# Slice attention that sums normalised rows and projects the sums, with the edge epilogue moved in and batched

### What does this kernel compute?

```python
# graph attention, after the edges: msg = feat[src] * a, a = e / s[dst]
out = segment_sum(msg, dst).reshape(N, 256) + gat_bias
x = x + h_in + leaky_relu(out, 0.01)
# slice attention, 8 heads of 64, 64 slices a head, on layernorm(x)
fx_mid = (xn @ W_fx + b_fx) per head;  x_mid = (xn @ W_x + b_x) per head
slice_weights = softmax((x_mid @ W_slice + b_slice) / temp)
slice_token = einsum('bhnc,bhng->bhgc', fx_mid, slice_weights) / (slice_weights.sum(n) + 1e-5)
q, k, v = slice_token @ W_q, W_k, W_v
out_slice = softmax(q @ k.T / 8) @ v
x = x + (einsum('bhgc,bhng->bhnc', out_slice, slice_weights) merged) @ W_out + b_out
# then the message graph part: layernorm(x), 50000 edges, a gated update; then 8 experts, top 2
```

### Which lines change?

The epilogue of `gat_edges` moves into the start of `slice_attention`, where each of its four operations covers five tiles at once, mixed with the statistics of the tiles. `acc` becomes a part of `large`. Two of the background batches go from `slice_attention` to `front`. In the pipeline over tiles the projection with `w_fx` and the addition of `b_fx` are gone: PE sums the normalised rows themselves (257 columns, the last one of ones, for each of four pairs of heads), and the sums are projected with `w_fx` once, in the chain for the slices. Rows are normalised by ACT. The last loop is written out and reads `soft_t` without a copy; it takes the statistics for `message_tables` as it goes.

```diff
-SENT_BY_SCORES, SENT_BY_SLICES, SENT_BY_MESSAGES = (0, 12), (12, 26), (26, EC // SEND)
+SENT_BY_SCORES, SENT_BY_SLICES, SENT_BY_MESSAGES = (0, 14), (14, 26), (26, EC // SEND)
...
-        acc = sb("acc", [P, NT * W])
+        acc = k.attended
...
-                acc3 = acc[:].rearrange("p (i c) -> p i c", c=W)
...
-                for i in range(NT):
-                    a, xsl, y = acc3[:, i, 0:D], k.xs[:, bass.ts(i, D)], top[:, i % 2, :]
-                    step(nc.vector.tensor_tensor(
-                        a.rearrange("p (h d) -> p h d", d=HD), a.rearrange("p (h d) -> p h d", d=HD),
-                        den3[:, i, :].unsqueeze(2).to_broadcast([P, H1, HD]), ALU.mult))
-                    step(nc.vector.tensor_tensor(a, a, bias[:], ALU.add))
-                    step(nc.vector.scalar_tensor_tensor(out=y, in0=a, scalar=0.01, in1=a, op0=ALU.mult, op1=ALU.max))
-                    step(nc.vector.tensor_tensor(xsl, xsl, y, ALU.add))
...
-        soft, fx = sb("soft", [P, 4, SI]), sb("fx", [P, 4, PAIRS, PD + 1])
+        gat_bias, den = sb("gat_bias", [P, D]), sb("den", [P, NT * H1])
+        lifted = sb("lifted", [P, 2, U, D])
+        mv = sb("mv", [P, 5, NT])
+        xn, xt = sb("xn", [P, 4, D + 1]), sb("xt", [P, 4, D])
+        soft = sb("soft", [P, 4, SI])
...
+                sums = k.attended.rearrange("p (i c) -> p i c", c=W)
+                den3 = den[:].rearrange("p (i h) -> p i h", h=H1)
+                step(nc.vector.tensor_scalar(den3, sums[:, :, D:], 1e-30, None, ALU.max))
+                step(nc.vector.reciprocal(den[:], den[:]))
+
+                def divide_sums(g):
+                    a = sums[:, g * U:(g + 1) * U, 0:D].rearrange("p i (h d) -> p i h d", d=HD)
+                    nc.vector.tensor_tensor(a, a, den3[:, g * U:(g + 1) * U, :].unsqueeze(3).to_broadcast([P, U, H1, HD]),
+                                            ALU.mult).then_inc(S["divided"], 1)
+
+                def add_bias(g):
+                    a = sums[:, g * U:(g + 1) * U, 0:D]
+                    dve.wait_ge(S["divided"], g + 1)
+                    nc.vector.tensor_tensor(a, a, gat_bias[:].unsqueeze(1).to_broadcast([P, U, D]),
+                                            ALU.add).then_inc(S["biased"], 1)
+
+                def rectify(g):
+                    a = sums[:, g * U:(g + 1) * U, 0:D]
+                    dve.wait_ge(S["biased"], g + 1)
+                    nc.vector.scalar_tensor_tensor(out=lifted[:, g % 2], in0=a, scalar=0.01, in1=a, op0=ALU.mult,
+                                                   op1=ALU.max).then_inc(S["rectified"], 1)
+
+                def add_attended(g):
+                    xsl = k.xs[:, g * U * D:(g + 1) * U * D].rearrange("p (i d) -> p i d", d=D)
+                    dve.wait_ge(S["rectified"], g + 1)
+                    nc.vector.tensor_tensor(xsl, xsl, lifted[:, g % 2], ALU.add).then_inc(S["attended"], 1)
+
+                def count_tiles(g):
+                    dve.wait_ge(S["attended"], g + 1)
+                    for i in range(g * U, (g + 1) * U):
+                        last = nc.vector.bn_stats(k.stats[:, bass.ts(i, 6)], k.xs[:, bass.ts(i, D)])
+                    last.then_inc(S["counted"], 1)
+
+                divide_sums(0)
+                dve.wait_ge(S["bias_loaded"], 16)
+                for g in range(GROUPS):
+                    if g < GROUPS - 1:
+                        divide_sums(g + 1)
+                    add_bias(g)
+                    if g:
+                        add_attended(g - 1)
+                    rectify(g)
...
+                    if g:
+                        count_tiles(g - 1)
+                add_attended(GROUPS - 1)
+                dve.wait_ge(S["copied"], 3)
...
                 last.then_inc(S["w_ready"], 1)
...
+                count_tiles(GROUPS - 1)
+                dve.wait_ge(S["counted"], GROUPS)
+                emit_moments(k, dve, k.stats, mv, S["stats_ready"], S["sqrt_ready"], step)
+                nc.vector.scalar_tensor_tensor(out=mv[:, 2, :], in0=mv[:, 0, :], scalar=-1.0, in1=mv[:, 4, :],
+                                               op0=ALU.mult, op1=ALU.mult).then_inc(S["scaled"], 1)
                 dve.wait_ge(S["bias_in"], 16)
...
-                def norm_row(i, o):
-                    if not isinstance(i, int) or i >= 4:
-                        dve.wait_ge(S["turned"], i - 3)
-                    nc.vector.tensor_scalar(xn[:, o, :], k.xs[:, bass.ts(i, D)], mv[:, 0, bass.ds(i, 1)],
-                                            mv[:, 4, bass.ds(i, 1)], ALU.subtract, ALU.mult).then_inc(S["normed"], 1)
                 def raise_scores(i, o):
-                    s3, bank = soft[:, o, :].rearrange("p (h g) -> p h g", g=SD), 2 + o % 2 * 4
+                    s3 = soft[:, o, :].rearrange("p (h g) -> p h g", g=SD)
                     dve.wait_ge(S["product"], i + 1)
 
                     if not isinstance(i, int) or i >= 4:
                         dve.wait_ge(S["tokens"], i - 3)
-                    nc.vector.tensor_tensor(soft[:, o, :], k.ps[:, bank + 1, :], b_sl[:], ALU.add).then_inc(S["peaked"], 1)
-                    nc.vector.tensor_tensor(fx[:, o, :, 0:PD],
-                                            k.ps[:, bank, :].rearrange("p (a b) -> p a b", b=PD),
-                                            b_fx[:].rearrange("p (a b) -> p a b", b=PD), ALU.add).then_inc(S["scored"], 1)
...
-                staggered(dve, [(norm_row, 0), (divide, 3), (raise_scores, 2)])
+                staggered(dve, [(divide, 3), (raise_scores, 2)])
...
+                step(nc.vector.tensor_tensor(agg[:], k.ps[:, 4:8, 0:D + 1],
+                                             norm[:].unsqueeze(2).to_broadcast([PD, PAIRS, D + 1]), ALU.mult))
+
+                dve.wait_ge(S["mid_pe"], 1)
+                step(nc.vector.tensor_copy(agg_t[:, 0].rearrange("p r n -> p (r n)"), k.ps[:, 0, :]))
+                dve.wait_ge(S["mid_pe"], 2)
+                for a, b in HALVES:
+                    last = nc.vector.tensor_copy(token_t[a:b, :, a:b], k.ps[a:b, 3, :].rearrange(
+                        "p (r c) -> p r c", c=PD)[:, :, a:b])
...
+                for i in range(NT):
+                    xsl = k.xs[:, bass.ts(i, D)]
+                    dve.wait_ge(S["result"], i + 1)
+                    nc.vector.tensor_tensor(xsl, xsl, k.ps[:, i % 4, 0:D], ALU.add).then_inc(S["added"], 1)
+                    if i:
+                        last = k.xs[:, bass.ts(i - 1, D)]
+                        dve.wait_ge(S["whole"], i)
+                        nc.vector.bn_stats(k.stats[:, bass.ts(i - 1, 6)], last).then_inc(S["counted"], 1)
+                    dve.wait_ge(S["added"], i + 1)
+                    nc.vector.tensor_tensor(xsl, xsl, b_out[:], ALU.add).then_inc(S["whole"], 1)
+                dve.wait_ge(S["whole"], NT)
+                nc.vector.bn_stats(k.stats[:, bass.ts(NT - 1, 6)], k.xs[:, bass.ts(NT - 1, D)]).then_inc(S["counted"], 1)
+                dve.wait_ge(S["counted"], GROUPS + NT)
 
...
+                def norm_row(i, o):
+
+                    if not isinstance(i, int) or i >= 4:
+                        act.wait_ge(S["tokens"], i - 3)
+                    nc.scalar.activation(xn[:, o, 0:D], k.xs[:, bass.ts(i, D)], ACT.Identity, bias=mv[:, 2, bass.ds(i, 1)],
+                                         scale=mv[:, 4, bass.ds(i, 1)]).then_inc(S["normed"], 1)
...
-                staggered(act, [(keep_turned, 4), (copy_turned, 0), (exponents, 2)])
+                staggered(act, [(exponents, 2), (norm_row, 0), (copy_turned, 0), (keep_turned, 3)])
...
-                    bank = 2 + o % 2 * 4
                     pe.wait_ge(S["turned_copied"], i + 1)
 
                     if not isinstance(i, int) or i >= 2:
-                        pe.wait_ge(S["scored"], i - 1)
-                    for b, w in ((bank, w_fx), (bank + 1, w_sl)):
-                        for c in range(KC):
-                            last = nc.tensor.matmul(k.ps[:, b, :], xt[:, o, bass.ts(c, P)], w[:, c, :],
-                                                    start=c == 0, stop=c == KC - 1)
+                        pe.wait_ge(S["raised"], i - 1)
+                    for c in range(KC):
+                        last = nc.tensor.matmul(k.ps[:, 2 + o % 2, :], xt[:, o, bass.ts(c, P)], w_sl[:, c, :],
+                                                start=c == 0, stop=c == KC - 1)
                     last.then_inc(S["product"], 1)
...
-                        last = nc.tensor.matmul(k.ps[:, 4 + r // 2, bass.ts(r % 2, PD + 1)], soft[:, o, bass.ts(r, PD)],
-                                                fx[:, o, r, :], start=False, stop=False, skip_group_check=True)
+                        last = nc.tensor.matmul(k.ps[:, 4 + r, 0:D + 1], soft[:, o, bass.ts(r, PD)], xn[:, o, :],
+                                                start=isinstance(i, int) and i == 0,
```

(148 more changed lines are left out.)

80 lines of the change are left out of this document (30 added, 50 removed).

### What did one profiled run look like?

How to read it: one execution, slowest core, us unless ns; L and a number is a source line. 1 busy time by engine, 2 the same in 40 slices (tenths; PEclk the granted TensorE clock), 3 DMA queues, 4 the chain that set the end, 5 groups by cost and what they waited for, 6 DMA issues and landing times. The chain is left out here.

```text
span 2468.9 us, 50159 instructions
## 1 busy us (share of the span) xinstructions
PE 1822.0 (74%) x10697; PEld 1382.9 (56%) x10698; DVE 1739.3 (70%) x4095; ACT 556.9 (23%) x983; POOL 1428.8 (58%) x1496
## 2 busy tenths in 40 slices
PE   3939823888888883498727888888885999158993
PEld 2418722655555562265613666666663676158993
DVE  6988893777777777688335676777766566776664
ACT  1200000111111110122101333333331222116662
POOL 0057776777777772577763777777774110307881
PEclk8969965888888886599769999999998999568997
DMA  3102203444444442100001444334434000332225
GB/s 106 40 14 105 75 1 103 110 110 111 109 110 109 111 108 30 39 1 1 1 11 58 107 107 105 104 105 105 105 105 82 1 0 0 99 111 78 85 85 185
DMA packets 218842, 186.94 MB, mean 76 GB/s; under 512 B 152970, under 2 KB 182924, under 8 KB 218510
## 3 DMA queue, kind: packets, MB, share of 16 engines
q0 software_dynamic: 58624, 126.32, 18.4%
q1 hardware_dynamic: 157000, 56.55, 9.2%
q10 hardware_dynamic: 3142, 3.20, 0.4%
HBM read 160.22 MB, written 25.70 MB: 75 GB/s over the span
## 5 line engine op out<-in xcount | busy, mean ns | idle before, releaser
L1573 POOL DMA_INDIRECT p_rows<-tab_msg_rows,p_rec x416 | 397.6, 956 | 162.3 <-issue 125.8
L913 POOL DMA_INDIRECT p_rows<-tab_gat_rows,p_rec x416 | 409.3, 984 | 139.9 <-issue 125.2
L177 POOL DMA_INDIRECT tab_rec_src<-p_pair,p_place x392 | 405.7, 1035 | 137.8 <-issue 114.8
L1104 PE MATMUL banks<-p_msg,p_hot 128*128 128x264 f32 x832 | 315.9, 526 | 6.1 <-DVE p_acc L980 6.1
L1705 PE MATMUL banks<-large,p_hot_t 128*128 x832 | 210.1, 396 | 91.2 <-DVE p_msg L1613 82.1
L1624 DVE TENSOR_TENSOR large<-large,banks 128x257 f32 x416 | 173.8, 418 | 137.7 <-issue 114.3
L1705 PEld LDWEIGHTS banks<-large,p_hot_t 128*128 128x128 f32 x832 | 151.6, 192 | 148.8 <-issue 132.2
L1104 PEld LDWEIGHTS banks<-p_msg,p_hot 128*128 128x128 f32 x832 | 182.4, 248 | 93.1 <-DVE p_acc L980 59.1
L1715 PE MATMUL banks<-p_msg,p_hot 128*128 128x257 f32 x832 | 200.2, 383 | 4.1 <-DVE large L1624 4.1
L980 DVE TENSOR_TENSOR p_acc<-p_acc,banks 128x264 f32 x416 | 177.7, 427 | 32.3 <-issue 5.3
L1094 PEld LDWEIGHTS banks<-el_er,p_hot_t 128*128 128x128 f32 x832 | 107.4, 201 | 123.8 <-issue 123.4
(11 more groups left out here) (467 smaller groups left out, 3864.3 us busy)
## 6 DMA issues: line engine op xcount, KB each, us to landing
p_low<-tab_low_rows SPq DMA_DIRECT2D x14, 896.0 KB
p_rec<-tab_rec_gat SPq DMA_DIRECT2D x416, 9.0 KB
p_rows<-tab_gat_rows,p_rec POOLq DMA_INDIRECT x416, 2.8
p_rec<-tab_rec_src SPq DMA_DIRECT2D x416, 1.0 KB
p_rows<-tab_msg_rows,p_rec POOLq DMA_INDIRECT x416, 2.7
tab_rec_src<-p_pair,p_place POOLq DMA_INDIRECT x392
p_w_l<-in_e_w SPq DMA_DIRECT2D x8, 512.0 KB, 8.8
p_w<-in_e_w SPq DMA_DIRECT2D x8, 512.0 KB
```

Source lines behind the costliest of these rows:

```text
L177: nc.gpsimd.indirect_dma_start(table[0:EP, :], bass.IndirectOffsetOnAxis(ap=place[:, s, j:j + 1], axis=0), pair[:, s, j, :], None).then_in ...
L913: nc.gpsimd.indirect_dma_start(rows[:, s, :], None, t["gat_rows"][:, :], bass.IndirectOffsetOnAxis(ap=rec[:, s, 0:1], axis=0)).then_inc(ro ...
L1104: nc.tensor.matmul(k.ps[:, 4 + n, 0:W], hot[:, c * BATCH + n, :], msg[:, c, n, :], start=True, stop=True).then_inc(multiplied, 1)
L1573: nc.gpsimd.indirect_dma_start(rows[:, s, :], None, t["msg_rows"][:, :], bass.IndirectOffsetOnAxis(ap=rec[:, s, 0:1], axis=0)).then_inc(ro ...
```

### What were the times without the change?

| what | before |
|---|---|
| time, median of three | 2477.31 us |
| time of the profiled execution | 2470.59 us |
| its span | 2468.9 us |
| busy share of the span | PE 74%, DVE 70%, POOL 58%, ACT 23% |
| mean granted TensorE clock | 0.855 of full speed |
| `gat_edges`, last sum added by DVE | 957.7 us |
| epilogue on DVE | 957.7 to 1005.4 us |
| `slice_attention`, first operation on POOL | 1006.8 us |
| first row normalised there / last softmax product | 1032.1 / 1165.0 us |
| first result added to `xs` | 1200.3 us |
| first matmul of `message_tables` | 1293.3 us |

### What happened to the run time?

Faster: a run takes 0.87% less time than it did.

The changed kernel takes 2455.45 us (median of four, 2452.53 to 2456.27) against 2475.85 of the kernel before on the same chip: ratio 0.9913, 95% interval 0.9894 to 0.9931, so 20.4 us less. Its profiled execution took 2452.53 us, its span 2450.8.

What follows compares the result with a forecast made beforehand. The prediction took POOL to bound `front` and, after the change, the row work to bound the slice stage. Terms +37 - 50 - 9 = -22 us gave 2455 us, range 2430 to 2485, with faster at 0.77.

Steps and rivals of the forecast that it cites:

- +37 for `front`: In `front`, two more background batches of 18.6 us each add 37 us to the time.
- -50 for the slice stage: At the end of `slice_attention`, the next stage starts near 1231 us, 50 us earlier, before the front's 37 is added.
- -9 for the statistics: In the stage after the slice stage, its own 8.65 us of statistics are lost.
- the chain for the slices: Between tile loop and last loop in the slice stage, the chain gets 4 us longer, to 36 us.
- Two batches in the front are paid in full: In `front`, where POOL was last, two more batches cost 2 x 18.6 = 37 us, all on the path.
- The row work sets the end of the slice stage: In the slice stage, POOL is done near 1186 us, could end it at 1195; row work ends at 1229.
- The tile loop gets slower although TensorE has less to do: In the slice stage's tile loop, a chain across DVE, ACT and PE takes 5.4 us a tile against 4.93.
- The prediction's own best case: In the tile loop, waits overlap better, at 4.4 us a tile, and the kernel takes 2430 us.
- The small terms: In the slice stage: epilogue with statistics 41 us instead of 58, chain for the slices 36, last loop 43 instead of 49.
- The rival, half the TensorE clock: In the tile loop, idling PE halves its clock: about 8 us a tile, 65 more, near 2520; slower overall 0.11.

### Why was the prediction right?

**The time.** 2455 us was forecast, 2455.45 measured, by a sum of +37 for `front`, -50 for the slice stage and -9 for the statistics. The traces show +41, -51 (the next stage begins at 1271.1 instead of 1280.8, in spite of the 41) and -8. What carried the result is the move of the epilogue: with the epilogue moved and batched alone, and everything else as before, the kernel took 2443.89 us, 32 us less than its 2475.98. In the kernel before, POOL's 14 batches of edge sends began behind the epilogue, at 1007.5 us, and DVE sat idle for 31.5 us at the end of the stage until POOL was done; with the epilogue moved in, it runs beside the sends, and they began at 961.6. The rest of the change gave some 11 us back.

That the forecast was met to half a microsecond is luck. In the row work the tile loop ended some 4 us later than forecast and the chain for the slices was 4 us shorter; `front` was 4 us dearer; and the kernel before ran at 2475.85 beside the change, 1.5 us under the 2477.31 that the forecast started from. The measured gain is 20.4 us, 18.1 in the traces, against 22 forecast.

**Two batches in the front are paid in full.** Forecast 37, measured 41: the batches took 18.55 us each, the sends before them 1.8 us more, and the end of the stage 2.3 more. With the batches put back, the changed kernel took 2440.38 us: moving them costs 15 us net by the medians, 11 by the ratios to the kernel before (0.9913 and 0.987). The forecast's own figures spoke against the move: with two batches more (37 us) POOL would have been done near 1223 and the stage could have ended near 1232, where the row work ended it anyway at 1231. It added the 37 and did not ask what they bought. In the kernel before, the same split of the batches alone made the time 5.7 us longer: it shortened DVE's wait from 31.5 to 1.3 us and `front` grew by 40.5. With the normalisation put first on ACT, the place of the two batches hardly matters: 2439.07 us with them in `front`, 2437.60 with them in the slice stage.

**The row work sets the end of the slice stage.** Right: POOL's last send was at 1249.3 and the row work ended at 1269.9. But the margin was mis-sized. Forecast was an end by POOL's work 34 us ahead of the row work's; measured, POOL was idle for 20.8 us, of which 9.3 pass between its last send and the next stage also where POOL is last. I had put 12 batches at 226 us, the pace of the kernel before; they took 248 (1002.1 to 1250.3). While DVE ran the epilogue, 20 sends took 1.75 us each instead of 0.96, which is 16 of the 22 us. With a shorter row work POOL soon is the limit: with the normalisation put first and the two batches back in the stage, DVE idled 39.9 us, and the time was only 2.8 us under that with the batches back alone.

**The tile loop gets slower although TensorE has less to do.** Forecast 5.4 us a tile against 4.93, measured 5.54, and the chain is the forecast one: scores on DVE, exponential and normalisation on ACT, then turning and projecting on PE. Its terms as forecast, 2.0, 0.7, 0.4 and 2.2, add up to 5.3, not 5.4. In a tile of the changed kernel (from 1121.59 us) they took 2.17, 0.54, 0.63 and 2.20. So the normalisation was mis-sized: I took 0.4 us, as on DVE (0.41); on ACT the operation takes 0.586. The Trainium skill, ScalarE: Activation LUTs, section What ACT_TABLE_LOAD costs, gives 186 ns and 0.833 ns a column, and about 93 ns for each scale or bias read from a tile; by that page 256 columns with both take an estimated 585 ns, and the trace agrees. PE lost some 1.7 us of projection a tile (the 48.8 us of its row would give 1.95, but they hold the start of the loop at a lower clock), was left with 4.2 us of work, and waited about 1.3 us in every tile for ACT. With the normalisation issued ahead of the exponential the 25 tiles took 124.4 us instead of 140.7, so the order on ACT is shown to be the cause. The prediction's own best case, 4.4 us a tile if the waits overlap better, was not reached: with that order it stopped at 4.98 over the 25 tiles, as before the change (124.2 us). By the waits, the sums now hold the four places of `xn` until three tiles later, and ACT waits for a place; that step is read from the trace and not tested by a run.

**The small terms.** The epilogue with statistics took 40.0 us (41 forecast), and the first row was normalised at 1044.6, or 1003.4 once the 41.2 of the front are taken off (1003 forecast). Before, epilogue and statistics took 58 us; of the 18 us won, batching is only about 5, since done tile by tile at the same place they took 45.2. The chain for the slices was forecast 4 us longer and came out 1.1 shorter from the last softmax product to the first row result. In part that is because the products for q and k took 0.22 us each, not the 0.43 of the trace before; the twelve products that project the sums took 4.2 us together. The last loop took 42.9 (43 forecast).

**The clock.** The rival, half the TensorE clock through the loop once PE idles in every tile, did not come: the granted clock was 1.00, the 2.4 GHz level, from 1090 to 1185 us, with PE busy 73.0 of 95 us. It did rise later than before. From 1045 to 1055 us it was 0.50, the 1.2 GHz level, with PE busy 5.3 of 10 us, and it reached 1.00 only at about 1066, 15 us behind the first score; before the change it was 1.00 from the first score on (1040), with PE busy 7 of the 7 us from 1037. At 5.54 us a tile from the start the stretch from first score to last product would have been near 137 us instead of 140.7, so I estimate this at 4 us. Windows of the changed kernel (stretch, length, busy us of PE, PEld, DVE, ACT, POOL with counts, clock, DMA share, GB/s):

```profile
1045.00:1090.00 45.00, 32.21 (x104) 17.91 (x104) 24.39 (x40) 14.79 (x29) 33.91 (x38) 0.80 0.02 2
1090.00:1140.00 50.00, 38.68 (x162) 24.94 (x162) 32.95 (x54) 18.50 (x36) 37.61 (x42) 1.00 0.02 1
1140.00:1185.00 45.00, 34.32 (x144) 21.89 (x143) 29.44 (x48) 16.63 (x32) 32.61 (x35) 1.00 0.02 1
```

**What the summed rows were worth.** The kernel with the epilogue alone (2443.89 us) and the changed kernel with its batches put back (2440.38) differ in the summed rows, the last loop and the statistics taken early. By their ratios to the kernel before, 0.9868 and 0.987, they are equal. In both POOL ended the stage, so a shorter row work could not have shown in the time. From the epilogue to the end of the rows it took 261.9 us in the old form and 270.0 in the new, with the 8.3 us of the next stage's statistics inside: all but equal. With the normalisation put first on ACT it took 254.4 in the new form, which would be worth something only where POOL does not end the stage; no run compares the two forms there.

### What carries over to other kernels?

Where background work on one engine ends a stage, look first at when it may begin: the 32 us came from taking an epilogue out from ahead of it, not from less work. Moving a piece of it to another stage costs its full length there unless that stage has slack of its own, and brings back no more than the wait that it removes: here 41 us paid, and the kernel 11 to 15 us faster with the piece put back. Background work that is moved beside other work may also run slower there: 17 of the 46 us of head start were lost so. An operation that moves to another engine should be placed in that engine's order by who waits for it: here one tuple in a list was worth 16 us of the tile loop.

### What did the runs show of the hardware?

Single sends of POOL, 0.96 us alone, were held up beside runs of DVE operations with two inputs in SBUF, in all six kernels with the epilogue moved in: the longest took 5.87 to 7.11 us. Timeline of POOL in the changed kernel, beside the epilogue:

```profile
1014.06 1.10 POOL L177 DMA_INDIRECT tab_rec_src<-p_pair,p_place  x1 [0.30 <-issue]
1015.47 0.96 POOL L177 DMA_INDIRECT tab_rec_src<-p_pair,p_place  x1 [0.30 <-issue]
1016.74 5.67 POOL L177 DMA_INDIRECT tab_rec_src<-p_pair,p_place  x1 [0.31 <-issue]
1022.71 0.95 POOL L177 DMA_INDIRECT tab_rec_src<-p_pair,p_place  x1 [0.30 <-issue]
1023.96 5.87 POOL L177 DMA_INDIRECT tab_rec_src<-p_pair,p_place  x1 [0.30 <-issue]
```

DVE ran four such operations without a gap from 1015.89 to 1021.57; the send that began in them ended at 1022.41, beside the statistics, which read one input. Cutting the operations to 256 columns did not help: back to back they held single sends for 7.11 and 6.97 us. The Trainium skill, SBUF — State Buffer, section SBUF: two separate sides, calls the port pair of the two engines an exclusive lock, which a DVE operation with two SBUF inputs takes against a GpSimd operation that reads SBUF, and not a shared bandwidth. That a send is held as a whole, until just behind the run, fits this. But the send from 1016.74 was held beside three more operations and not only the one in which it began, and the sends from 1006.9 to 1015.2, beside operations of the same kind, took only 1.1 to 1.2 us. So the trace agrees in part; what decides whether a send is held stays open.

A batched operation of 1280 columns took 1.48 us and one of 256 columns 0.42. Back to back, without a wait between them, the long ones followed each other every 1.40 us, and five short ones every 1.68, which over the 20 batched operations is 5.6 us. That is why batching won only 5 us over short operations in a row, and more over the old form, which waited after each operation and took 0.46 for it.
